# Attention matmuls in 32-row tiles, with scores and row maxima in three shared two-bank slots

### What is the reference?

```python
q = (x @ Wq).reshape(b, t, 2 * H, HD).transpose(0, 2, 1, 3) * scaling   # H = 16, HD = 8
k = (x @ Wk).reshape(b, t, 2 * H, HD).transpose(0, 2, 1, 3)
v = (x @ Wv).reshape(b, t, H, 2 * HD).transpose(0, 2, 1, 3)
scores = jnp.einsum('bhqd,bhkd->bhqk', q, k)
causal = jnp.triu(jnp.full((t, t), -jnp.inf, dtype=jnp.float32), 1)
aw = jax.nn.softmax((scores + causal).astype(jnp.float32), axis=-1)
...
aw = aw.reshape(b, H, 2, t, t)
aw = aw[:, :, 0] - lam * aw[:, :, 1]
attn = jnp.einsum('bhqk,bhkd->bhqd', aw, v)
```

### Which lines change?

The halves of queries and keys of a step are stored side by side in one tensor of 128 rows: 32 rows for each sub-head, of which three in four carry the halves. The fourth row of each group holds zeros for the queries and ones for the keys; these pads are stored to HBM once, at the start, and the memsets of the rings go. A step's load is one DMA instead of five, and the row maxima come in by one DMA instead of four. Scores and maxima matmuls contract over the 32 rows of their sub-head, and the two sub-heads of a pair write to two different banks. PSUM has three slots of two banks; fills of scores and of maxima take them in turn, six of each in a step instead of five and eleven. VectorE reduces both banks of a slot in one instruction, up to 1024 columns, in eight reductions a step instead of eleven. The maxima's halves are made by GpSimd instead of VectorE, with the maxima in two buffers.

```diff
 def load_kq(sp, D, K, S, i, j):
 
-    rows = 3 * D.HD
-    sp.dma_start(K.k_ring[0:3 * D.ROWS, j, :].bitcast(F32),
-                 S.k[bass.ds(i, 1)].rearrange("g s r c t -> (g s r c) t").bitcast(F32)
+    sp.dma_start(K.qk_ring[:, j].rearrange("p w t -> p (w t)").bitcast(F32),
+                 S.qk[bass.ds(i, 1)].rearrange("g p w t -> (g p) (w t)").bitcast(F32)
                  ).then_inc(K.kq_loaded[j], 16)
-    for s in range(D.SH):
-        sp.dma_start(K.q_ring[s * rows:(s + 1) * rows, j, s, :].bitcast(F32),
-                     S.q[bass.ds(i, 1), s].rearrange("g r c t -> (g r c) t").bitcast(F32)
-                     ).then_inc(K.kq_loaded[j], 16)
+
+
+def queries(K, j, s):
+
+    return K.qk_ring[32 * s:32 * s + 32, j, 0, :]
+
+
+def keys(K, j, s):
+
+    return K.qk_ring[32 * s:32 * s + 32, j, 1, :]
...
+            sp.wait_ge(M.pads_set, 2)
+            pad_rows = S.qk.rearrange("i (x c) w t -> (i x) c (w t)", c=4)
+            for n in range(D.STEPS * 32 // P):
+                sp.dma_start(pad_rows[n * P:(n + 1) * P, 3, :].bitcast(F32),
+                             M.pads[:, :, :].rearrange("p w t -> p (w t)")).then_inc(K.pads_stored, 16)
             store(0)
-            sp.wait_ge(M.rings_set, 2)
+            sp.wait_ge(K.pads_stored, 16 * (D.STEPS * 32 // P))
             sp.wait_ge(K.parts_stored, PARTS_STORED)
...
-            pool.memset(K.k_ring[:, :, :].bitcast(F32), 1.0).then_inc(M.rings_set, 1)
-            pool.memset(K.q_ring[:, :, :, :].bitcast(F32), 0.0).then_inc(M.rings_set, 1)
...
-        made["ps_s"] = st.enter_context(nc.psum_tensor("ps_s", [P, 2, 2, 512], F32))
-        banks("ps_m", 2)
-        made["ps_t"] = made["ps_x"] = made["ps_m"]
+        tensor("neg_max", [P, 2, TB, SH])
+        tensor("neg_max2", [P, TB, SH, 2], F32R)
+        made["ps_a"] = st.enter_context(nc.psum_tensor("ps_a", [P, 3, 2, 512], F32))
+        made["ps_t"] = made["ps_x"] = [made["ps_a"][:, 1, n, :] for n in range(2)]
...
+        CHUNKS = 6
         WEIGHT_ROUNDS = NX // RING
-
-        FILLS = [(3, [s]) for s in range(SH)] + [(2, [s]) for s in range(SH)] + [(1, [0, 1]), (1, [2, 3])] \
-            + [(0, list(range(SH)))]
-        NF = len(FILLS)
+        LAST_SLOTS = (0, 2)
+
+        def pair_of(u):
+            return 2 * (u % 2)
+
+        def slot_of(u, alone):
+            return LAST_SLOTS[u % 2] if alone else (2 * u) % 3
...
+            def halves(i, j):
+
+                pool.wait_ge(M.max_read, CHUNKS * i + CHUNKS)
+                if not (isinstance(i, int) and i == 0):
+                    pool.wait_ge(M.m_turned, i)
+                stand(pool, M.passed)
+                pool.tensor_copy(M.neg_max2[:, :, :, 0], M.neg_max[:, j % 2]).then_inc(M.max_step, 1)
+                pool.wait_ge(M.max_step, i + 1)
+                pool.tensor_tensor(M.neg_max2[:, :, :, 1], M.neg_max[:, j % 2],
+                                   M.neg_max2[:, :, :, 0].bitcast(F32), ALU.subtract
+                                   ).then_inc(M.max_halves, 1)
...
+            def step(i, j, first=False, last=False, weights=True):
+                if not (last and j == RING - 1):
+                    halves(i + 1, j + 1)
+                pool.wait_ge(M.exp_done, CHUNKS * i + 2)
                 stand(pool, M.passed)
                 cut(M.probs[:, 0:2].rearrange("p u n q -> p (u n) q")[:, :, 0:P])
-                pool.wait_ge(M.exp_done, CHUNKS * i + 4 + 2)
+                pool.wait_ge(M.exp_done, CHUNKS * i + 4)
                 stand(pool, M.passed)
                 tiles = M.probs[:, 2:4].rearrange("p u n q -> p (u n) q")
                 cut(tiles[:, :, 0:P])
                 cut(tiles[:, :, T - P:T])
-                pool.wait_ge(M.exp_done, CHUNKS * i + 5 + 2)
+                pool.wait_ge(M.exp_done, CHUNKS * i + 6)
                 stand(pool, M.passed)
-                halves = M.probs[:, 4].rearrange("p n (a q) -> p (n a) q", a=2)
-                cut(halves[:, :, 0:P])
+                cut(M.probs[:, 4].rearrange("p n (a q) -> p (n a) q", a=2)[:, :, 0:P])
                 if not first:
...
+            def exp(i, u, alone):
+                ps = M.ps_a[:, slot_of(u, alone)]
                 act.wait_ge(M.s_filled, CHUNKS * i + u + 1)
 
                 act.wait_ge(M.pv_stage, 3 * i + u // 2 + 1)
-                act.activation(M.probs[:, u], M.ps_s[:, parity], ACT.Exp).then_inc(M.exp_done, 1)
+                if u < 4:
+                    act.activation(M.probs[:, u], ps, ACT.Exp).then_inc(M.exp_done, 1)
+                else:
+                    half = M.probs[:, 4].rearrange("p n (a q) -> p (n a) q", a=2)
+                    act.activation(half[:, pair_of(u):pair_of(u) + 2, :], ps[:, :, 0:2 * P], ACT.Exp
+                                   ).then_inc(M.exp_done, 1)
...
-                exp(i, 0, (CHUNKS * j) % 2)
+                alone = last and j >= RING - 2
+                exp(i, 0, alone)
+                exp(i, 1, alone)
                 if not first:
                     copy_pv(i - 1)
                 if not (last and j == RING - 1):
                     copy_max(i + 1, (j + 1) % RING)
-                exp(i, 1, (CHUNKS * j + 1) % 2)
                 for u in range(2, CHUNKS):
-                    exp(i, u, (CHUNKS * j + u) % 2)
+                    exp(i, u, alone)
...
-            def reduce(i, j, f, first=False):
-                tile, heads = FILLS[f]
-                if f == 0 and not first:
-                    dve.wait_ge(M.max_halves, i)
-                dve.wait_ge(M.max_filled, NF * i + f + 1)
-                dve.tensor_reduce(M.neg_max[:, tile, heads[0]:heads[-1] + 1],
-                                  M.ps_m[(NF * j + f) % 2][:, 0:len(heads) * (tile + 1) * P]
-                                  .rearrange("p (s k) -> p s k", s=len(heads)),
-                                  AX.X, ALU.max, negate=True).then_inc(M.max_read, 1)
-
-            def halves(i, first=False):
-                dve.wait_ge(M.max_read, NF * i + NF + 2)
-                if not first:
-                    dve.wait_ge(M.m_turned, i)
-                dve.tensor_copy(M.neg_max2[:, :, 0, :], M.neg_max[:, :, :]).then_inc(M.max_step, 1)
-                dve.wait_ge(M.max_step, i + 1)
-                dve.tensor_tensor(M.neg_max2[:, :, 1, :], M.neg_max[:, :, :],
-                                  M.neg_max2[:, :, 0, :].bitcast(F32), ALU.subtract
-                                  ).then_inc(M.max_halves, 1)
+            def largest(i, j, u):
+
+                s = pair_of(u)
+                ps = M.ps_a[:, (2 * u + 1) % 3]
+                dve.wait_ge(M.max_filled, CHUNKS * i + u + 1)
+                for tile, col in (((3, 0),), ((2, 0), (0, 3 * P)), ((1, 0),))[u // 2]:
+                    ins = dve.tensor_reduce(M.neg_max[:, j % 2, tile, s:s + 2],
+                                            ps[:, :, col:col + (tile + 1) * P], AX.X, ALU.max, negate=True)
+                ins.then_inc(M.max_read, 1)
...
-                for f in range(NF):
+                if ahead:
+                    dve.wait_ge(M.max_halves, i + 1)
+                for u in range(CHUNKS):
                     if ahead:
-                        reduce(i + 2, (j + 2) % RING, f)
-                    if f == 3 and not first:
+                        largest(i + 2, (j + 2) % RING, u)
+                    if u == 3 and not first:
                         store(i - 1, (j - 1) % RING)
-                if ahead:
-                    halves(i + 2)
...
-            def scores(i, j, u):
-
-                parity = (CHUNKS * j + u) % 2
+            def scores(i, j, u, alone=False):
+
+                ps = M.ps_a[:, slot_of(u, alone)]
                 if u == 0:
-                    pe.wait_ge(m_loaded[j], 16 * SH * (rounds[0] + 1))
-                pe.wait_ge(M.exp_done, CHUNKS * i + u + 1)
-                for n, s, kb, col in chunk(u):
-                    q0 = kb * P
-                    ins = pe.matmul(M.ps_s[:, parity, n, col:col + T - q0],
-                                    K.k_ring[:, j, q0:q0 + P], K.q_ring[:, j, s, q0:T],
-                                    start=True, stop=True)
+                    pe.wait_ge(m_loaded[j], 16 * (rounds[0] + 1))
+                if alone and u >= 2 or alone == "both":
+                    pe.wait_ge(M.exp_done, CHUNKS * i + u - 1)
+                else:
+                    pe.wait_ge(M.max_read, CHUNKS * i + 2 * CHUNKS + u - 1)
+                for kb, col in (((0, 0),), ((1, 0), (3, 3 * P)), ((2, 0),))[u // 2]:
+                    for n in range(2):
+                        s, q0 = pair_of(u) + n, kb * P
+                        ins = pe.matmul(ps[:, n, col:col + T - q0], keys(K, j, s)[:, q0:q0 + P],
+                                        queries(K, j, s)[:, q0:T], start=col == 0, stop=kb != 1)
                 ins.then_inc(M.s_filled, 1)
 
-            def maxima(i, j, f):
-
-                tile, heads = FILLS[f]
-                ps = M.ps_m[(NF * j + f) % 2]
-                n_k = (tile + 1) * P
```

(179 more changed lines are left out.)

### What did one profiled run look like?

How to read it: one execution, slowest core, us unless ns; L and a number is a source line. 1 busy time by engine, 2 the same in 40 slices (tenths; PEclk the granted TensorE clock), 3 DMA queues, 4 the chain that set the end, 5 groups by cost and what they waited for, 6 DMA issues and landing times. The chain is left out here.

```text
span 758.6 us, 13727 instructions
## 1 busy us (share of the span) xinstructions
PE 679.7 (90%) x4059; PEld 473.5 (62%) x4091; DVE 515.0 (68%) x989; ACT 352.0 (46%) x511; POOL 279.9 (37%) x373
## 2 busy tenths in 40 slices
PE   2988998999999999999999866889898879897996
PEld 1874654665666566666665544666676667676774
DVE  5845664777777777777777435678577768666765
ACT  2441453665666566555556632334433434343342
POOL 9100133444444444333334353234233333242442
PEclk9995798999999999999999998899999999999999
DMA  5463384222212221211111101521231114211530
GB/s 167 161 216 111 99 314 139 59 67 74 74 54 72 74 71 54 60 47 43 38 50 59 57 1 35 93 69 29 57 98 55 43 33 107 69 41 27 127 97 29
DMA packets 50117, 60.14 MB, mean 79 GB/s; under 512 B 6224, under 2 KB 29280, under 8 KB 50080
## 3 DMA queue, kind: packets, MB, share of 16 engines
q1 hardware_dynamic: 48416, 58.64, 27.0%
q10 hardware_dynamic: 1664, 1.07, 0.5%
HBM read 42.12 MB, written 17.04 MB: 78 GB/s over the span
## 5 line engine op out<-in xcount | busy, mean ns | idle before, releaser
L844 DVE TENSOR_REDUCE attend_neg_max<-attend_ps_m 128x1 f32<-128x512 f32 (+3 forms) x352 | 220.5, 640 | 105.5 <-PE attend_ps_m L946 96.6
L780 ACT ACTIVATE attend_probs<-ps_s 128x1024 f32<-128x1024 f32 x160 | 161.4, 1022 | 135.1 <-PE ps_s L930 135.1
L719 POOL TENSOR_SCALAR_AFFINE_SELECT attend_probs<-attend_probs 128x512 f32<-128x512 f32 x128 | 80.0, 637 | 256.8 <-ACT attend_probs L780 256.8
L942 PE MATMUL attend_ps_m<-k_ring,q_ring 96*128 96x256 f32 (+3 forms) x512 | 168.1, 385 | 6.8 <-DVEq L835 5.4
L1178 POOL TENSOR_TENSOR experts_act<-experts_relu,experts_weight 128x512 f32<-128x512 f32 x64 | 85.6, 1338 | 149.4 <-ACT experts_relu L1244 125.8
L1118 DVE TENSOR_TENSOR k_ring<-experts_act,k_ring 128x512 fp32r<-128x512 f32 x76 | 85.5, 1125 | 71.3 <-ACT k_ring L1250 68.4
L942 PEld LDWEIGHTS attend_ps_m<-k_ring,q_ring 96*128 96x128 f32 x512 | 88.1, 197 | 72.9 <-issue 42.9
L930 PE MATMUL ps_s<-q_ring,k_ring 128*128 128x384 f32 (+3 forms) x512 | 123.0, 353 | 5.7 <-issue 5.3
L1244 ACT ACTIVATE experts_relu<-experts_ps_h 128x512 f32<-128x512 f32 x80 | 47.8, 598 | 140.9 <-PE experts_ps_h L89 140.9
L968 PE MATMUL attend_ps_pv<-attend_probs,v_ring 128*17 128x512 f32 (+3 forms) x1024 | 93.9, 440 | 1.7 <-POOL attend_probs L719 1.6
L930 PEld LDWEIGHTS ps_s<-q_ring,k_ring 128*128 128x128 f32 x512 | 79.5, 197 | 10.5 <-issue 7.5
(11 more groups left out here) (173 smaller groups left out, 854.1 us busy)
## 6 DMA issues: line engine op xcount, KB each, us to landing
experts_weight<-comb_rows SPq DMA_DIRECT2D x64, 256.0 KB, 3.3
k_ring<-k_halves SPq DMA_DIRECT2D x32, 192.0 KB
q_ring<-q_halves SPq DMA_DIRECT2D x128, 48.0 KB
q_halves<-ffn_h SPq DMA_DIRECT2D x8, 512.0 KB, 4.2
k_halves<-ffn_h SPq DMA_DIRECT2D x8, 512.0 KB, 4.6
values<-v_stage SPq DMA_DIRECT2D x4, 544.0 KB, 6.0
v_ring<-values SPq DMA_DIRECT2D x32, 68.0 KB, 1.8
q_halves<-ffn_l SPq DMA_DIRECT2D x8, 256.0 KB, 3.4
```

The costliest lines, as they stand in the source:

```text
L719: pool.affine_select(out=view, in_=view, pattern=[[0, SH], [1, P]], compare_op=ALU.is_ge, fill=0.0, base=0, channel_multiplier=-1).then_in ...
L780: act.activation(M.probs[:, u], M.ps_s[:, parity], ACT.Exp).then_inc(M.exp_done, 1)
L844: dve.tensor_reduce(M.neg_max[:, tile, heads[0]:heads[-1] + 1], M.ps_m[(NF * j + f) % 2][:, 0:len(heads) * (tile + 1) * P] .rearrange("p ( ...
L942: pe.matmul(ps[:, n * n_k:(n + 1) * n_k], K.q_ring[0:3 * ROWS, j, s, tile * P:(tile + 1) * P], K.k_ring[0:3 * ROWS, j, 0:n_k], start=n == ...
```

### How long did it take before?

| | |
|---|---|
| median of 3 runs | 760.75 us (754.01 to 763.71) |
| the profiled execution's span | 758.6 us |
| TensorE busy | 679.7 us, 90% |
| VectorE busy | 515.0 us, 68% |
| ScalarE busy | 352.0 us, 46% |
| GpSimd busy | 279.9 us, 37% |
| GpSimd, one cut of the diagonal blocks (L719), from 180 to 280 us | 637 ns |
| GpSimd, the parts of one mix (L728 twice, L732), same stretch | 408, 412 and 454 ns |
| ScalarE, one copy of the maxima's halves (L784), same stretch | 577 ns |

### Faster or slower?

New time over old: 1.051, so slower.

The changed kernel takes 799.0 us (795.57 to 800.84), against 758.01 us of the kernel before in the same runs: 1.051 times as long, interval 1.047 to 1.055. The forecast was 720 us. The profiled execution's span is 793.8 us.

What follows compares the result with a forecast made beforehand. TensorE bounded the attention steps at 10.85 us; afterwards VectorE and slot waits would. Saving 12 x 1.85 + 20 x 1.05 = 43 us, less some 2 us for padding stores, takes 760.75 to about 720 us, 8 times in 10 within 695 to 752.

Steps and rivals of the forecast that it cites:

- TensorE's work falls from 10.85 to 8.2 us a step: Attention steps: pairing score and maxima matmuls of two sub-heads takes off 45%, or 2.6 us, leaving TensorE 8.2 us.
- the 2.8 us of the forecast: Attention steps: the time the prediction gave the maxima matmuls per step before the change, beside about 3.1 us for scores.
- weight step: One of the first twenty or so attention steps, in which the experts' weights are loaded; forecast at 9.8 us.
- A second loop gives 9.8 us in the weight steps, 9.0 us in the others: Attention: slot waits make about 9.0 us; in twenty steps a loop through GpSimd makes 3.8 + 1.7 + 4.3 = 9.8 us.
- the prediction had 43: All 32 attention steps: 12 x 1.85 + 20 x 1.05 = 43 us less, before the padding stores.
- VectorE's reductions cost 6.6 us a step: Attention steps: eight reductions instead of eleven, at 1.06 ns an element and 0.15 us fixed; 7.6 us with the stores.
- The padding stores give back some 2 us: Kernel start: 4 MB of padding stores ahead of the first loads lose some 2 us of the gain.
- The strongest way to slower: the pairs do not overlap, 787 us: Attention: separate weight loads prevent overlap, slot waits add to 10.85 us; 11.6 us a step. Slower in any way: 0.08.

### Why was the prediction wrong?

**The main cause.** The change made the kernel slower because its score and maxima matmuls, over 32 rows instead of 128 and 96, let TensorE's granted clock fall from 1.00 to 0.81 in the attention (180 to 400 us). It alternates between 2.4 and 1.2 GHz. A step that is wholly at full clock takes 10.76 us (the first twenty or so) or 9.7 us (the later ones), one with half clock in it 13.3 to 13.9 us, and the mean of 23 steps is 12.52 us against 10.85 before. By an estimate from these lengths, the 23 steps would have taken 16 x 10.76 + 7 x 9.72 = 240 us at full clock; they took 288, so the clock costs 48 us in them, more than the 41 us by which the whole kernel became slower. Three runs show the cause. The kernel before, with the same matmuls cut to 32 rows and their columns, order and waits left alone, ran the whole attention at a clock of 0.50 and took 1100 us (one run). The changed kernel with 128-row matmuls in the same slots had a clock of 1.00 and 773.5 us. The changed kernel with matmuls over 128 rows that only add zeros put beside its own had a clock of 1.00 too, and took 762.6 us instead of 799.0 in spite of the added work.

**"TensorE's work falls from 10.85 to 8.2 us a step".** The pairing itself works: two score matmuls of 512 columns hold TensorE for 0.33 us instead of 0.66. The Trainium skill, TensorE: Matmul & The Clock Gate, in the part on packing small matmuls, states that matmuls in different row groups run at the same time; the trace agrees. Counted from the start of each matmul to the start of the next, in a step of each kernel at full clock, scores went from 2.98 to 2.12 us and maxima from 3.35 to 2.00 us (the 2.8 us of the forecast was misread), so pairing saves 2.2 us and not 2.6. Masks, transposes and value products grew by 0.67 us, 0.47 of it where they hand over to 32-row matmuls, so the work of a step at full clock is 9.3 us, 1.1 more than forecast. The step lengths at full clock, 10.76 and 9.7 us, are still below the 10.85 of before, so that alone would have left the kernel faster.

The step that failed is that this sum took durations read at a clock of 1.00 and put the loss by the clock at nothing: at the granted clock of 0.81 the steps took 12.52 us on average. The trace before had a clock below 1.00 already, around the start of the attention, with TensorE busy for 24.2 of 25 us, mostly on maxima matmuls over 96 rows with short gaps for VectorE. In these two lines of the kernel before, the first busy time is TensorE's and the third number from the end is the granted clock:

```profile
60.00:85.00 25.00, 24.20 (x75) 15.20 (x77) 16.82 (x31) 4.69 (x6) 0.10 (x1) 0.50 0.14 41
180.00:400.00 220.00, 219.57 (x1664) 137.91 (x1682) 161.27 (x324) 129.03 (x155) 89.42 (x153) 1.00 0.20 58
```

The prediction did not ask what would keep the clock up once the matmuls got narrower.

**Busy is not what counts.** The same page of the Trainium skill says, in the part on the clock gate, that the clock depends on how busy the engine has been. A reader who takes the profile's busy share for that is misled here: with the maxima's halves back on VectorE, TensorE was busy for 213.4 of 220 us and its clock was 0.72, and the kernel before cut to 32 rows was busy for all 220 us at 0.50. With the zero matmuls it was busy for 211.6 us, less than 213.4, at 1.00. No run here shows the exact measure that the chip takes; they show that the rows a matmul drives enter it.

**The gaps were no cause of the clock.** Moving the maxima's halves back to VectorE removed a gap of about 1 us a weight step and left the time at 797.5 us: the steps at full clock became shorter (9.71 instead of 10.76 us), but the granted clock from 180 to 400 us was lower, 0.72 instead of 0.81.

**"A second loop gives 9.8 us in the weight steps, 9.0 us in the others".** The loop through GpSimd (last exponential, cut, mix, the 1.28 us subtraction, the maxima's halves) is real and was named rightly; at full clock it gives 10.76 us, 1 us more than forecast, and the other steps take 9.7 us, 0.7 more. With the clock held at 1.00 by the zero matmuls, taking the halves off GpSimd brought the weight steps from 11.2 to 10.6 us and the kernel from 762.6 to 750.0 us. So even at full clock the change would have given, by an estimate from these lengths, 20 x 0.09 + 12 x 1.13 = 15 us in the steps, where the prediction had 43.

**"VectorE's reductions cost 6.6 us a step".** This held: one reduction took 1225 and 958 ns for 1024 and 768 columns, where 1.06 ns an element and 0.15 us fixed gave 1.23 and 0.96 us. VectorE's busy time a step fell from 7.97 to 7.14 us, the move of the halves included, and bought nothing, since TensorE set the pace.

**"The padding stores give back some 2 us".** They did not show as a loss. The first exponential came 12.2 us earlier than before (68.6 us instead of 80.8). The loads of a step are now one transfer instead of five and the first maxima matmul starts at 54.5 us instead of 59.8; the rest was won in the first maxima. From the first exponential to the start of the last one the attention grew from 353.5 to 402.6 us; that, less those 12.2 us, is 36.9 us, nearly all of the loss (the profiled span grew by 35.2 us).

**"The strongest way to slower: the pairs do not overlap, 787 us".** The end was near that figure by luck, for the reason was another: the pairs overlap at either clock, their starts at most 14 ns apart between 100 and 400 us.

### What carries over to other kernels?

Before TensorE work is packed into narrower row tiles, read the granted clock of the stretch and ask what will hold it: durations read at 1.00 don't hold at 0.50. A stretch with TensorE busy to 97% and a clock of 0.72 was the sign here that the matmuls, not the waits, were the trouble; six additions of 128-row zero matmuls a step gave back 36 us. Moving a small operation to an engine that looks idle can close a loop: compare the step lengths at one clock, or the clock hides it.

### What did the runs show of the hardware that was not expected?

- With matmuls over 32 rows instead of 128 and 96, at the same columns and order, the granted clock was 0.50 instead of 1.00, for some 670 us without a gap in TensorE's work.
- Six additions of 512 columns of zero bf16 matmul over 128 rows a step brought it from 0.81 to 1.00 (180 to 400 us) and cost 0.4 us in a step of 10.76 and 0.85 us in one of 9.72.
- Fewer gaps went with a lower clock, 0.72 against 0.81, in the same stretch.
- Ahead of a 32-row matmul, the last 128-row mask or transpose held TensorE for 0.15 to 0.20 us at full clock; ahead of a 128-row one in the same order, for 0.03 us.
